# The second pass's first two pieces are split and convolved earlier, and a piece's halves stored one by one

## The diff under test

The first piece's high and low parts go into `th_hi` and `th_lo` and are made in the last image's stage, ScalarE's in the block before the last and VectorE's in the last; its convolution is put between two attention products of the last block. The second piece is split ahead of the affine values, and half of its convolution runs before them. The mean of the convolved y goes to another PSUM bank, with a semaphore of its own, and the steps on it stand ahead of those on the Gram product. A store waits for its own half's sum with x alone.

```diff
-        wy_mean = cov_ps[:, 0, C:C + CH]
+        wy_mean = y_ps[:, 0:CH]
...
+        def early(t, n):
+            return isinstance(t, int) and (t, n) == FIRST[0]
+
+        def y2_parts(t, n):
+            if early(t, n):
+                return th_hi[:, :, :], th_lo[:, :, :]
+            s = 2 * turn(t, n)
+            return ring_hi[:, s:s + 2, :], ring_lo[:, s:s + 2, :]
...
@@ TensorE, main() @@
+                        if last_image(v) and k == K - 1 and s == 4:
+                            pe.wait_ge(f_stored, tile(B, 0, 0))
+                            output_conv2(*FIRST[0])
...
@@ TensorE, after the last image @@
             pe.wait_ge(y_mean_made, 3)
-            per_channel(wy_mean, W32, y_mean[:, 1:2])
+            per_channel(wy_mean, W32, y_mean[:, 1:2]).then_inc(wy_mean_mm, 1)
...
-            pe.wait_ge(f_stored, tile(B, 0, 0))
-            output_conv2(*FIRST[0])
+            output_conv2(*FIRST[1], cs=range(1))
             pe.wait_ge(affine_ready, 1)
-            pe.wait_ge(y_copied, B * K)
-            for piece in FIRST[1:]:
+            output_conv2(*FIRST[1], cs=range(1, CH))
+            for piece in FIRST[2:]:
                 output_conv2(*piece)
...
@@ ScalarE, main() @@
+                        if last_image(v) and k == K - 2 and j == 6:
+                            y2_hi(*FIRST[0])
...
@@ ScalarE, store() @@
-                act.wait_ge(x_added, before(t, n) * CH + CH)
                 b, cols = in_dram(t, n)
                 for c in range(CH):
+                    act.wait_ge(x_added, before(t, n) * CH + c + 1)
...
@@ ScalarE, after the last image @@
             yT_hi(B - 1, K - 1)
-            y2_hi(*FIRST[0])
+            y2_hi(*FIRST[1])
...
@@ VectorE, main() @@
+                        if last_image(v) and k == K - 1 and j == 1:
+                            y2_lo(*FIRST[0])
...
@@ VectorE, after the last image @@
-            y2_lo(*FIRST[0])
             keep_gram(B - 1)
...
+            dve.wait_ge(wy_mean_mm, 1)
+            link(nc.vector.tensor_copy(tmp, wy_mean))
+            link(nc.vector.tensor_tensor(tmp2, tmp, tmp, ALU.mult))
+            link(nc.vector.tensor_tensor(mean_all, tmp, chans[:, :, 0], ALU.add))
+            link(nc.vector.tensor_tensor(centred, chans[:, :, 0], mean_all, ALU.subtract))
             dve.wait_ge(gram_W_mm, 1)
             nc.vector.scalar_tensor_tensor(W_gram, gram_W, 1.0 / (B * N), W32,
                                            ALU.mult, ALU.mult).then_inc(prod_made, 1)
+            y2_lo(*FIRST[1])
             dve.wait_ge(wy_sq_mm, 1)
-            link(nc.vector.tensor_copy(tmp, wy_mean))
-            link(nc.vector.tensor_tensor(tmp2, tmp, tmp, ALU.mult))
-            link(nc.vector.tensor_tensor(centred, wy_sq, tmp2, ALU.subtract))
-            nc.vector.tensor_scalar(var_eps, centred, 0.0, BN_EPS, ALU.max, ALU.add).then_inc(var_made, 1)
-            link(nc.vector.tensor_tensor(mean_all, tmp, chans[:, :, 0], ALU.add))
-            link(nc.vector.tensor_tensor(centred, chans[:, :, 0], mean_all, ALU.subtract))
+            link(nc.vector.tensor_tensor(tmp, wy_sq, tmp2, ALU.subtract))
+            nc.vector.tensor_scalar(var_eps, tmp, 0.0, BN_EPS, ALU.max, ALU.add).then_inc(var_made, 1)
```

More of the change, by code:

```diff
@@ L202, in nonlocal_block_kernel @@
         prod_made = sem("prod_made")
+        wy_mean_mm = sem("wy_mean_mm")
         var_made = sem("var_made")
@@ L551, in gram_add, with output_conv2 @@
                 last.then_inc(gram_mm, 1)
+            def output_conv2(t, n, cs=range(CH)):
+                pe.wait_ge(y2_lo_made, before(t, n) + 1)
+                hi, lo = y2_parts(t, n)
+                for c in cs:
+                    wait(pe, x_added, before(t, n) * CH + (c - 3))
+                    for h in range(2):
+                        cols = slice(c * P, (c + 1) * P)
+                        last = split_product(pairs[CH * turn(t, n) + c][:, h, :],
+                                             [(W_hi[:, cols], W_lo[:, cols], hi[:, h, :], lo[:, h, :])],
+                                             True, True)
+                    last.then_inc(wy2_mm, 1)
             def projections(b, v=None):
@@ L599, in _ @@
             main(None, B - 1)
+            pe.wait_ge(y_copied, B * K)
             transpose_y(B - 1, K - 1)
@@ L761, in projections, with y2_hi @@
                     exp_hi(e, 0, 3)
+            def y2_hi(t, n):
+                act.wait_ge(y2_in[n], t * 16 + 16)
+                wait(act, wy2_mm, before(t, n) * CH - CH)
+                nc.scalar.activation(y2_parts(t, n)[0], y2[n], ACT.Identity).then_inc(y2_hi_made, 1)
             def main(b=None, v=None, ks=range(K)):
@@ L816, in _ @@
             copy_y(B - 1, K - 1)
[L819 to L823, removed]
             def scale_shift(t, n):
@@ L845, in second @@
                 for piece, nxt in zip(pieces, pieces[1:] + [following]):
-                    if nxt:
+                    if nxt and former:
                         y2_hi(*nxt)
@@ L1035, in projections, with y2_lo @@
                     scaled_g_lo(e, 0, 5)
+            def y2_lo(t, n):
+                dve.wait_ge(y2_hi_made, before(t, n) + 1)
+                hi, lo = y2_parts(t, n)
+                nc.vector.tensor_tensor(lo, y2[n], f32(hi), ALU.subtract).then_inc(y2_lo_made, 1)
             def main(b=None, v=None, ks=range(K), u=None):
@@ L1065, in main @@
                         half_max(b, 0)
[L1067 to L1071, removed]
             low_of_weights()
@@ L1120, in _ @@
                                            ALU.mult, ALU.add).then_inc(gram_summed, 1)
-            dve.wait_ge(gram_W_mm, 1)
-            nc.vector.scalar_tensor_tensor(W_gram, gram_W, 1.0 / (B * N), W32,
-                                           ALU.mult, ALU.mult).then_inc(prod_made, 1)
             count = [0]
@@ L1134, in _ @@
             var_eps, root, guess, mean_all, tmp, tmp2, centred = (bn_tmp[:, i, :] for i in range(7))
-            dve.wait_ge(wy_sq_mm, 1)
+            dve.wait_ge(wy_mean_mm, 1)
             link(nc.vector.tensor_copy(tmp, wy_mean))
             link(nc.vector.tensor_tensor(tmp2, tmp, tmp, ALU.mult))
-            link(nc.vector.tensor_tensor(centred, wy_sq, tmp2, ALU.subtract))
-            nc.vector.tensor_scalar(var_eps, centred, 0.0, BN_EPS, ALU.max, ALU.add).then_inc(var_made, 1)
             link(nc.vector.tensor_tensor(mean_all, tmp, chans[:, :, 0], ALU.add))
             link(nc.vector.tensor_tensor(centred, chans[:, :, 0], mean_all, ALU.subtract))
+            dve.wait_ge(gram_W_mm, 1)
+            nc.vector.scalar_tensor_tensor(W_gram, gram_W, 1.0 / (B * N), W32,
+                                           ALU.mult, ALU.mult).then_inc(prod_made, 1)
+            y2_lo(*FIRST[1])
+            dve.wait_ge(wy_sq_mm, 1)
+            link(nc.vector.tensor_tensor(tmp, wy_sq, tmp2, ALU.subtract))
+            nc.vector.tensor_scalar(var_eps, tmp, 0.0, BN_EPS, ALU.max, ALU.add).then_inc(var_made, 1)
             dve.wait_ge(sqrt_done, 1)
@@ L1159, in add_x, with second @@
                                             ALU.add).then_inc(x_added, 1)
-            def second(pieces, following):
-                for piece, nxt in zip(pieces, pieces[1:] + [following]):
-                    if nxt:
+            def second(pieces, following, made=0):
+                for i, (piece, nxt) in enumerate(zip(pieces, pieces[1:] + [following])):
+                    if nxt and i + 1 > made:
                         y2_lo(*nxt)
                     add_x(*piece)
-            second(FIRST, (1, 0))
+            second(FIRST, (1, 0), 1)
             with dve.Fori(1, ROUNDS) as t:
```

## The computation

```python
g_x = maxpool2(conv1x1(x, g_w, g_b)).reshape(b, inter, -1).transpose(0, 2, 1)
theta_x = conv1x1(x, theta_w, theta_b).reshape(b, inter, -1).transpose(0, 2, 1)
phi_x = maxpool2(conv1x1(x, phi_w, phi_b)).reshape(b, inter, -1)
f = jnp.einsum('bni,bis->bns', theta_x, phi_x)
y = jnp.einsum('bns,bsi->bni', jax.nn.softmax(f, axis=1), g_x)
y = y.transpose(0, 2, 1).reshape(b, inter, h, w)
wy = conv1x1(y, W_w, W_b)
mean = wy.mean(axis=(0, 2, 3))
var = ((wy - mean[None, :, None, None]) ** 2).mean(axis=(0, 2, 3))
wy = (wy - mean[None, :, None, None]) * jax.lax.rsqrt(var + BN_EPS)[None, :, None, None]
return wy * bn_gamma[None, :, None, None] + bn_beta[None, :, None, None] + x
```

## The kernel as it stood

| what | before |
|---|---|
| median of 3 runs | 2574.47 us (2572.56 to 2575.34) |
| profiled execution, own time | 2575.16 us |
| its span | 2573.4 us |
| TensorE matmul busy | 2353.7 us (91%) |
| VectorE busy | 1956.3 us (76%) |
| ScalarE busy | 1739.6 us (68%) |
| GpSimd busy | 1154.8 us (45%) |
| chain that ended last, by engine | POOL 35%, issue 33%, SPq 10%, PE 10% |
| DMA engines busy, last seven of 40 slices | 70% in the first of them, 90% or more in the six others |

### Its profile

One profiled execution on the slowest core, in us unless ns is written; L12 is line 12 of the kernel. 1 busy time (PEld: TensorE's weight loads), 2 busy tenths in 40 slices (PEclk: granted clock), 3 DMA queues, 4 the chain that ended last, 5 costly groups with the idle time before them and its releaser, 6 DMA issues.

```text
span 2573.4 us, 40219 instructions
## 1 busy us (share of the span) xinstructions
PE 2353.7 (91%) x10378; PEld 1878.5 (73%) x10378; DVE 1956.3 (76%) x4069; ACT 1739.6 (68%) x2737; POOL 1154.8 (45%) x836
## 2 busy tenths in 40 slices
PE   8999999999999999999999999999999978666565
PEld 7777787878787878787878787878788756544444
DVE  6886878787888887787878787878796966755555
ACT  2767676868686868676767676776767686655554
POOL 3455555555555555555555554555554535000000
PEclk9999999999999999999999999999999989987787
DMA  4212122221212121303031303131312127999999
GB/s 133 94 51 78 66 79 70 68 71 64 84 51 94 44 98 44 104 29 114 33 110 37 110 33 106 41 106 37 104 44 82 50 82 257 329 403 400 400 405 379
DMA packets 168920, 320.64 MB, mean 125 GB/s; under 512 B 13280, under 2 KB 13920, under 8 KB 168800
## 3 DMA queue, kind: packets, MB, share of 16 engines
q1 hardware_dynamic: 115808, 218.80, 24.8%
q10 hardware_dynamic: 52992, 100.68, 10.3%
HBM read 193.60 MB, written 125.83 MB: 124 GB/s over the span
## 4 chain that ended last, share of the span: by engine, by line
POOL 35%; issue 33%; SPq 10%; PE 10%; DVE 2%; DMA 2%; ACT 2%; POOLq 1%; ACTq 0%; DVEq 0%
POOL ring_lo L1197 23%; SPq L409 7%; POOL ring_lo L1179 6%; SPq L407 4%; POOL th_lo L1186 3%; POOL gn_lo L1179 2%; PE ty_ps L451 2%; PE f_ps L451 1%; PE ty_ps L453 1%; PE ty_ps L452 1%; PE f_ps L452 1%; PE f_ps L453 1%; DVE scores L1158 1%; DMA scores<-y_dram 1%; DMA y_dram<-y 1%
## 5 line engine op out<-in xcount | busy, mean ns | idle before, releaser
L1197 POOL TENSOR_TENSOR ring_lo<-scores,ring_hi 128x512 fp32r<-128x512 f32 x512 | 728.3, 1426 | 650.1 <-ACT ring_hi L667 632.8
L667 ACT ACTIVATE ring_hi<-scores 128x512 fp32r<-128x512 f32 x1016 | 604.3, 625 | 241.0 <-PE ty_ps L453 225.9
L934 DVE TENSOR_SCALAR_CACHE_REDUCE scores<-f_ps 128x512 f32<-128x512 f32 x1024 | 676.1, 683 | 92.8 <-PE f_ps L453 81.8
L941 DVE TENSOR_TENSOR ring_lo<-scores,ring_hi 128x512 fp32r<-128x512 f32 x512 | 507.7, 992 | 116.7 <-ACT ring_hi L667 115.0
L652 ACT ACTIVATE scores<-scores,neg_max 128x2048 f32<-128x2048 f32 x256 | 511.7, 2000 | 20.2 <-DVE neg_max L948 11.5
L451 PE MATMUL ty_ps<-ring_hi,gn_lo 128*128 128x512 f32 x1024 | 421.5, 412 | 30.3 <-DVE gn_lo L985 14.0
L451 PE MATMUL f_ps<-th_hi,phi_lo 128*128 128x512 f32 x1024 | 407.9, 398 | 13.3 <-DVE scores L934 13.3
L453 PE MATMUL ty_ps<-ring_hi,gn_hi 128*128 128x512 f32 x1024 | 402.2, 393 | 0.0
L452 PE MATMUL ty_ps<-ring_lo,gn_hi 128*128 128x512 f32 x1024 | 402.1, 393 | 0.0
L452 PE MATMUL f_ps<-th_lo,phi_hi 128*128 128x512 f32 x1024 | 400.8, 391 | 0.0
L453 PE MATMUL f_ps<-th_hi,phi_hi 128*128 128x512 f32 x1024 | 400.0, 391 | 0.0
(11 more groups left out here) (134 smaller groups left out, 3757.7 us busy)
## 6 DMA issues: line engine op xcount, KB each, us to landing
scores<-x_dram SPq DMA_DIRECT2D x126, 512.0 KB, 15.6
out_dram<-scores ACTq DMA_DIRECT2D x126, 512.0 KB, 8.1
x_raw<-x_dram SPq DMA_DIRECT2D x97, 512.0 KB, 3.6
y_dram<-y ACTq DMA_DIRECT2D x128, 256.0 KB, 2.0
scores<-y_dram SPq DMA_DIRECT2D x62, 512.0 KB, 15.9
y_dram<-th SPq DMA_DIRECT2D x96, 256.0 KB, 2.1
th<-y_dram SPq DMA_DIRECT2D x96, 256.0 KB, 2.7
x_raw<-x_dram SPq DMA_DIRECT2D x64, 256.0 KB, 3.0
```

What stands on the lines that cost most here:

```text
L667: nc.scalar.activation(ring_hi[:, slot(j), :], exp_tile(k, j), ACT.Identity).then_inc(p_hi_made, 1)
L934: nc.vector.tensor_scalar(exp_tile(k, j), f_ps[:, j % 4, :], 1.0, None, ALU.mult, ALU.max, accum_out=block_max[:, j, k:k + 1]).then_inc(f_ ...
L941: nc.vector.tensor_tensor(ring_lo[:, slot(j), :], exp_tile(k, j), f32(ring_hi[:, slot(j), :]), ALU.subtract).then_inc(p_lo_dve, 1)
L1197: nc.gpsimd.tensor_tensor(ring_lo[:, slot(j), :], exp_tile(k, j), f32(ring_hi[:, slot(j), :]), ALU.subtract).then_inc(p_lo_pool, 1)
```

## Forecast, written ahead of the run

The prediction took the kernel to be bound by its transfers from about 2200 us and by the chain of statistics before. Its terms, 1.6 + 0.5 + 0.8 = 2.9 us off 2574.5, gave 2571.6 us, range 2568.5 to 2574.5 us.

## Timing with the edit

About level: a run takes 0.35% less time than it did.

| what | before | after |
|---|---|---|
| median | 2574.39 us (6 runs, 2572.56 to 2575.34) | 2563.68 us (6 runs, 2562.87 to 2569.64) |
| ratio, 95% interval | | 0.9965 (0.9952 to 0.9977) |
| profiled execution, its span | 2573.4 us | 2567.8 us |

The ratio was estimated apart from the medians, whose quotient is 0.9958; by the ratio the gain is 9.0 us (5.9 to 12.4). The profiled execution after is the longest of its six (2569.64 us), so its trace shows only about half of the gain; a later profile of the same kernel, among the experiments, shows the rest.

A forecast was written before the change was run, and what follows sets the result against it.

The forecast's parts named there:

- the very end of the kernel: Last piece: its first half leaves about 1.1 us before 2568.59 us, worth 0.8 us.
- The step that failed: From about 2200 us to the end: the kernel is bound by its transfers, the DMA engines busy all the time.
- The convolution of the first piece: Last image: 12 matmuls, some 2.8 us; TensorE waited 1.68 us there, about 1 us of delay reaches the last product.
- The wait ahead of the last copy: Before the last y is copied: 1.65 us of waiting for the store of the y before, which stays.
- the term of 1.6 us: Chain of statistics: the first store, issued at 2190.20 us before, goes out near 2188.6 us, 1.6 us sooner.
- The 0.5 us for a faster start of the transfers: Up to 2200 us: the faster start fills a little of the transfers' gap, an estimated 0.5 us.
- terms (without the end's): Ahead of 2200 us: 1.6 us for the earlier first store and 0.5 us for filling the transfers' gap.

The follow-up runs named there:

- The early work alone: The kernel after, with a store's wait put back to the sum of both halves; early splits, early convolution and reordered chain stay: 2572.77 us, ratio 0.9997.

## Afterwards

### Why the prediction was wrong

**Main cause.** Three quarters of the measured gain come from a part of the change that the prediction counted at the very end of the kernel alone (0.8 us): a store waits for its own half's sum and no longer for both. Alone it brought 7.8 of the 10.7 us (2566.56 against 2574.34 us), and the kernel after with the wait for both halves put back lost 8.6 us (2572.77 against 2564.19 us). In the first twelve pieces or so of the second pass the kernel was not limited by its transfers but by a loop of two engines: ScalarE issued both halves' stores (0.38 and 0.53 us) only when VectorE had added x to both halves, and queued behind them was the next piece's scaling (1.19 us), for which VectorE's next additions (2.37 us) waited. With the waits between them, that made 4.65 us a piece. Storing the first half while the second is added took one issue out: 4.10 us a piece.

**The step that failed** is the first: from about 2200 us to the end the kernel is bound by its transfers, since the DMA engines are busy all the time there. It was read from a busy share of 1.01 between 2200 and 2205 us, and the rate beside it in the same row was passed over: 355 GB/s. Over the stretch from 2200 to 2250 us the share was 1.03 at 361 GB/s, while between 2250 and 2550 us, where transfers are the limit, 1.05 went with 402 GB/s. Two points of busy share hid a tenth of the rate. In three profiles with the shorter loop (two of the kernel after, one with the halves' stores alone) the same stretch moved 370, 391 and 381 GB/s at shares of 1.04 and 1.05. The Trainium skill, on the page "Perfetto Trace Analysis", section "Identifying the Most-Contended Engine", calls occupancy misleading for DMA, because there are 16 DMA engines, and has HBM utilization, a measure of throughput, used instead. This trace agrees that the busy share misleads, by the numbers above. The chain of waits of the kernel before showed it too: up to some 2242 us it ran through additions, issues and scalings, and through transfers and the queue of loads only behind that (start, us, what):

```profile
2242.39 9.91 DMA out_dram<-scores
...
2253.59 4.05 SPq L409
```

**How 0.55 us a piece becomes a gain at the end.** Behind the loop, what is left to be moved goes at the limit's rate, so bytes moved earlier come off the end. In the profile of the kernel after that took 2564.19 us, the stretch from 2200 to 2250 us moved (391 - 361) x 50 us = 1.5 MB more than before, which is 3.7 us at 406 GB/s; that from 2190 to 2200 us moved 0.33 MB more, 0.8 us; and that from 2185 to 2190 us, where nothing was moved before, 0.94 MB, 2.3 us. With 1.4 us from the last addition to the end, that makes 8.2 of the 11.0 us between the two spans (2573.4 and 2562.4 us). The other 3 us are the rate behind 2250 us, 406 against 402 GB/s, and it is not shown that the change made them: a longer execution of the same kernel ran at 402.

These sums hold the early work too. With the halves' stores alone, in a profile of 2570.80 us, 1.2 MB more were moved up to 2250 us, 3.1 us, and the end took 1.4 us less: 4.5 us, where the span is 4.4 us shorter than before. Its rate behind 2250 us, 404 against 402 GB/s, should have given another 1.5 us, so such sums are good to a us or two.

**What was right.** The convolution of the first piece was forecast to fit into the slack of the last image, and it did: from the first copy of y in that image to the last it took 49.65 us before, and 48.98 and 49.40 us in two traces after. The wait ahead of the last copy was forecast to stay and did not: the copy now waits for TensorE. The first store was forecast near 2188.6 us and left at 2187.61 us in one trace and 2186.60 us in another, so the term of 1.6 us was 2.6 to 3.6 us. Counted from the last image's first copy of y it came 3.7 and 3.8 us sooner than before; with the early work kept and whole pieces stored it came 2.3 us sooner, and the rest is the first half's leaving ahead of the second. The 0.5 us for a faster start of the transfers was not measured by itself. The end was forecast to gain 0.8 us and gained 1.2 to 1.4 (3.65 and 3.41 us instead of 4.84 us from the last addition to the end). The early work alone, whose terms (without the end's) came to 2.1 us, measured 1.6 us, with an interval that includes none: its size is not shown more closely than that.

**A check from the other side.** When, in the kernel before, ScalarE scaled each of the first twelve pieces ahead of issuing the former piece's stores, both halves still stored together, the pieces came 3.4 to 3.5 us apart and the kernel took 2568.91 us, 5.4 us less than before. So a shorter loop makes a gain even where stores are not split.

**What stays open.** The executions spread widely: 2561.58 to 2569.64 us over 11 runs of the kernel after, 2571.72 to 2577.87 us over 27 of the kernel before. Two profiles of the kernel after lay 2.4 us of that in the first sixteen pieces and 3 us in the rate of the transfers behind them. That rate was 402 GB/s in the profile before, 402 and 406 in these two, and 405 where ScalarE scaled ahead of issuing whole pieces' stores; why it differs was not found.

### What to carry to other kernels

Read a DMA-bound stretch by its GB/s against the best stretch of the same kernel, not by its busy share, and ask the chain of waits which engines it goes through there. Where one engine both issues stores and computes, an issue that waits for another engine's result holds up the computing queued behind it: let it wait for as little as it needs, or put it behind the work that the other engine waits for. Ahead of a stretch at the transfers' limit, count what a change wins in bytes that no longer have to be moved in that stretch.

### What the runs showed of the hardware

The first piece's low part, subtracted by VectorE, took 2.33 us in the last image, where all other instructions of this form, in the second pass, took 1.22 us. In the timeline of the kernel after, GpSimd runs two subtractions beside it:

```profile
2164.77 3.52 POOL L1209 TENSOR_TENSOR ring_lo<-scores,ring_hi 128x512 fp32r<-128x512 f32 x2 [0.50 <-ACT ring_hi L681]
2164.82 2.33 DVE L1055 TENSOR_TENSOR th_lo<-scores,th_hi 128x1024 fp32r<-128x1024 f32 x1
```

The Trainium skill, "SBUF — State Buffer", section "Who interferes with whom", says that a VectorE instruction with two inputs in SBUF contends with a GpSimd instruction that reads SBUF. The trace agrees as far as one case goes: in the second pass, where GpSimd is idle, none of these subtractions took longer than 1.23 us. TensorE waited 0.15 us for this subtraction; more than that the added 1.1 us are not shown to have cost.

A store's issue on ScalarE's queue took 0.38 to 0.64 us in the loop of the kernel before, and 2.38 us once where ScalarE scaled ahead of issuing the stores. An activation handed out before it goes on beside it: in the longer profile of the kernel after, one ran from 2187.27 us for 1.05 us while a store was issued from 2187.61 us. The issue, with what it waits for, delays what stands behind it in the queue: there the next scaling started at 2189.17 us, behind the second half's store.
